# A list of token rows and gathered tiles for the sparse feed-forward layers, and one layer with its second weights resident

### Which function is being tuned?

```python
flat = layernorm(x).reshape(1792, 256)
gates = softmax(flat @ Wg)                      # 8 experts
top_i = top_k(gates, k)                         # k = 2, 2, 1
for each expert e:
    rows = tokens that chose e                  # layer 1: the first 448
    y[rows] += gate * (act(rows_of_flat @ W1[e] + b1[e]) @ W2[e] + b2[e])
x = x + y
```

### What does the change do?

The token table `slots_in`, its zero fill and the scatters go. `route` stores the normalised tokens in order in a DRAM table `tokens` (ScalarE issues it, four transfers) and builds a list on the chip, `rows_of`: for each tile, lane by lane, the number of the token that belongs there. The list is a product of two one-hot tables that VectorE writes and TensorE multiplies and sums. The tile stages gather their rows by that list with an indirect transfer of GpSimd. `route` also works in four groups instead of two, with statistics and normalisation interleaved, and waits for its constants later; this holds for layer 3's `route` too. Layer 0 gets a tile stage of its own, `resident_tiles`: all eight `w2` and the biases stay in on-chip memory (`w2` loaded during `route`), only `w1` is loaded per tile, the loop over tiles is unrolled, and TensorE, ScalarE and VectorE each read the expert's number into a register and address `w2`, `b1` and `b2` by it.

```diff
@@ load_start
-            pool.memset(core.held["zeros"][:, :, :], 0.0).then_inc(core.filled_sem, 1)
...
-            sp.wait_ge(core.filled_sem, 1)
-            for r in range(core.slots_in.shape[0] // (B * T)):
-                sp.dma_start(core.slots_in[r * B * T:(r + 1) * B * T, :].rearrange("(t b) d -> t b d", b=B),
-                             core.held["zeros"][:, :, :]).then_inc(core.zeroed_sem, 16)
@@ route
-        GROUPS, GB = 2, B // 2
+        GROUPS, GB = 4, B // 4
...
-                if tile:
-
-                    for k in range(topk):
-                        pool.wait_ge(slots_ready.sem, slots_ready.at(k + 1))
-                        for b in range(B):
-                            pool.indirect_dma_start(
-                                out=slots[:, :],
-                                out_offset=bass.IndirectOffsetOnAxis(ap=core.slot_in[:, k, b:b + 1], axis=0),
-                                in_=h_all[:, b, :], in_offset=None).then_inc(scattered.sem, 16)
-                    pool.wait_ge(scattered.sem, scattered.at(16 * B * topk))
...
+                    for k in range(topk):
+                        for b in range(B):
+                            if b % (B // 2) == 0:
+
+                                pe.wait_ge(hot_ready.sem, hot_ready.at(2 * k + b // (B // 2) + 1))
+                            ins = pe.matmul(psI[0:CW, 0:NI], hot[b // (B // 2)][:, b % (B // 2), :], listed[k][:, b, :],
+                                            start=(k + b == 0), stop=(k == topk - 1 and b == B - 1))
...
+                    if tile and b % GB == GB - 1:
+
+                        g = b // GB
+                        act.wait_ge(normed_ready.sem, normed_ready.at(b + 1))
+                        act.dma_start(core.tokens[g * GB * T:(g + 1) * GB * T, :].rearrange("(b t) d -> t b d", t=T),
+                                      h_all[:, g * GB:(g + 1) * GB, :]).then_inc(tokens_stored.sem, 16)
...
-                v.wait_ge(weights.sem, weights.at(16 * len(loads)))
...
+                statistics(0)
+                statistics(1)
+                normalise(0)
+                statistics(2)
+                normalise(1)
+                statistics(3)
+                normalise(2)
+                normalise(3)
+
+                v.wait_ge(weights.sem, weights.at(16 * len(loads)))
...
+                        v.tensor_tensor(listed[k][:, :, :], of_list(to[:, :]),
+                                        at_list[:, 0:NI].unsqueeze(1).broadcast_to([T, B, NI]), ALU.is_ge)
+                        v.drain()
+                        v.tensor_reduce(row[:, :], listed[k][:, :, :], AX, ALU.add)
+                        v.drain()
+                        v.tensor_scalar(row[:, :], row[:, :], -1.0, float(CW), ALU.add, ALU.mult)
+                        v.drain()
+                        v.tensor_tensor(lane[:, :], to[:, :], row[:, :], ALU.subtract)
+                        v.tensor_tensor(listed[k][:, :, :], of_list(row[:, :]),
+                                        at_list[:, 0:NI].unsqueeze(1).broadcast_to([T, B, NI]), ALU.is_equal)
+                        v.drain()
+                        v.tensor_tensor(listed[k][:, :, :], listed[k][:, :, :], of_list(ids[:, :]), ALU.mult)
+                        for half in range(2):
...
+                            v.tensor_tensor(hot[half][:, :, :], lane[:, hs].unsqueeze(2).broadcast_to([T, B // 2, CW]),
+                                            lanes[:, :].unsqueeze(1).broadcast_to([T, B // 2, CW]), ALU.is_equal)\
+                                .then_inc(hot_ready.sem, 1)
...
+                    v.tensor_copy(core.rows_of[0:CW, 0:NI], psI[0:CW, 0:NI])
@@ resident_tiles, new (counters, ScalarE's xT and the store left out)
+        def expert_of(engine, t):
+            return engine.value_load(core.eid[0:1, t:t + 1], min_val=0, max_val=E - 1)
...
+                def load(t):
+                    e = expert_of(sp, t)
+                    if t >= 2:
+
+                        sp.wait_ge(h_made.sem, h_made.at(F * (t - 1)))
+                    sp.dma_start(w1[t % 2][:, :, :], w["w1"][bass.ds(e, 1)].rearrange("a p k f -> p (a k) f"))\
+                        .then_inc(w_here[t % 2].sem, 16)
...
+                    pool.indirect_dma_start(
+                        out=xs[t % 2][:, :], out_offset=None, in_=core.tokens[:, :],
+                        in_offset=bass.IndirectOffsetOnAxis(ap=core.rows_of[0:tile, t:t + 1], axis=0))\
+                        .then_inc(rows_here[t % 2].sem, 16)
...
+                pe.wait_ge(all_weights.sem, all_weights.at(16 * E))
+                for t in range(NT):
+
+                    pe.wait_ge(xT_taken.sem, xT_taken.at(t + 1))
+                    pe.wait_ge(w_here[t % 2].sem, w_here[t % 2].at(16 * (t // 2 + 1)))
+                    for f in range(F):
+
+                        pe.wait_ge(h_taken.sem, h_taken.at(F * t + (f - 3)))
+                        for k in range(DC):
+                            ins = pe.matmul(psH[f % 4][:, 0:tile], w1[t % 2][:, k, f * P:(f + 1) * P],
+                                            xT[:, k, :], start=(k == 0), stop=(k == DC - 1))
+                        ins.then_inc(h_made.sem, 1)
+                        if f == 3:
+                            e = expert_of(pe, t)
+                    if t + 1 < NT:
+                        turn(t + 1)
+
+                    pe.wait_ge(y_taken.sem, y_taken.at(t - 1))
+                    for f in range(F):
+
+                        pe.wait_ge(h_taken.sem, h_taken.at(F * t + (f + 1)))
+                        ins = pe.matmul(psY[t % 2][0:tile, 0:D], hidden[:, f, :],
+                                        w2[:, bass.ds(e, 1), f, :].rearrange("p a d -> p (a d)"),
+                                        start=(f == 0), stop=(f == F - 1))
+                    ins.then_inc(y_made.sem, 1)
...
+                    e = expert_of(act, t)
+                    for f in range(F):
+
+                        act.wait_ge(h_made.sem, h_made.at(F * t + (f + 1)))
+                        act.activation(hidden[:, f, :], psH[f % 4][:, 0:tile], func,
+                                       bias=b1[:, bass.ds(e, 1), f:f + 1].rearrange("p a f -> p (a f)"))\
+                            .then_inc(h_taken.sem, 1)
...
+                    dve.tensor_tensor(ys[t % 2][:, :], psY[t % 2][0:tile, 0:D],
+                                      b2[:, bass.ds(e, 1), :].rearrange("p a d -> p (a d)"), ALU.add)\
+                        .then_inc(y_taken.sem, 1)
@@ expert_tiles (layers 1 and 2)
-                    sp.dma_start(xs[t.par][:, :, :], rows(slots_in, t)).then_inc(x_here[t.par].sem, 16)
...
+                    for c in range(CH):
+                        pool.indirect_dma_start(
+                            out=xs[t % 2][:, c, :], out_offset=None, in_=core.tokens[:, :],
+                            in_offset=bass.IndirectOffsetOnAxis(ap=core.rows_of[0:CW, t * CH + c:t * CH + c + 1], axis=0))\
+                            .then_inc(rows_here[t % 2].sem, 16)
```

More of the change, by code:

```diff
@@ L1059, in route @@
     M = -(-B * T // tile) if tile else 0
-    slots = core.slots_in
+    CH = -(-tile // P) if tile else 0
+    CW = tile // CH if tile else 0
+    NI = NT * CH
     ctx = ExitStack()
@@ L1078, in route @@
         at_expert = sb("at_expert", [T, E])
-        m1, m2, i1, i2, total, kept, place = (sb(n, [T, B]) for n in ("m1", "m2", "i1", "i2", "total", "kept", "place"))
+        m1, m2, i1, i2, total, kept = (sb(n, [T, B]) for n in ("m1", "m2", "i1", "i2", "total", "kept"))
         if affine:
@@ L1094, in route @@
             spare = sb("spare", [T, topk, B])
+            place = [sb(f"place{k}", [T, B]) for k in range(topk)]
+            ids, at_list, lanes = sb("ids", [T, B]), sb("at_list", [T, NI + 1]), sb("lanes", [T, CW])
+            row, lane = (sb(n, [T, B]) for n in ("row", "lane"))
+            listed = [sb(f"listed{k}", [T, B, NI]) for k in range(topk)]
+            hot = [sb(f"hot{i}", [T, B // 2, CW]) for i in range(2)]
+            hot_read = core.counter("taken_O")
         weights = core.counter("weights")
@@ L1102, in route @@
         to_count, counted = core.counter("setup_done"), core.counter("cums")
-        slots_ready = core.counter("o_ready")
-        scattered = core.counter("scattered")
+        hot_ready = core.counter("o_ready")
+        tokens_stored = core.counter("tokens_stored")
+        next_here = core.counter("wide_weights")
         loads = [(wg, w["wg"])]
@@ L1112, in route @@
             loads += [(upto, core.consts["upto"]), (keepgoing, core.consts["keepgoing"].partition_broadcast(T)),
-                      (spare, core.consts["spare"][:, 0:topk, :])]
+                      (spare, core.consts["spare"][:, 0:topk, :]), (ids, core.consts["ids"]),
+                      (at_list, core.consts[f"at_list{CW}"][0:NI + 1].partition_broadcast(T)),
+                      (lanes, core.consts["lanes"][0:CW].partition_broadcast(T))]
             if how == "cap":
@@ L1156, in _ @@
```

(160 more changed lines are left out.)

30 lines of the change are left out of this document (14 added, 16 removed).

### Where does the old version spend its time?

The page is one execution under the profiler, slowest core; times in us unless marked ns, Lnnn a source line. Parts: engine busy times, 40 slices in busy tenths (PEclk is TensorE's granted clock), DMA queues, the critical chain, the costliest instruction groups (busy, mean ns, idle before and its releaser), DMA issues. The chain is left out here.

```text
span 3703.1 us, 62003 instructions
## 1 busy us (share of the span) xinstructions
PE 3152.0 (85%) x22206; PEld 2606.9 (70%) x22206; DVE 1554.8 (42%) x3515; ACT 1537.1 (42%) x4385; POOL 1248.5 (34%) x1366
## 2 busy tenths in 40 slices
PE   2888836997978828979999999759699999996998
PEld 1777735886756625657888888648578888875998
DVE  2777740002556620024444444300344444444776
ACT  1555512433346612215555555324255555552222
POOL 0000021001200030016777776410177777673111
PEclk9999967999989958989999999779899999996999
DMA  6565506884200024310000000168200000000000
GB/s 183 124 142 132 124 25 244 309 298 163 66 13 1 1 84 145 114 38 14 15 15 15 15 15 6 48 223 297 85 12 13 16 12 12 11 1 18 26 27 29
DMA packets 155601, 289.87 MB, mean 78 GB/s; under 512 B 53244, under 2 KB 127128, under 8 KB 137496
## 3 DMA queue, kind: packets, MB, share of 16 engines
q1 hardware_dynamic: 147672, 268.16, 23.4%
q0 software_dynamic: 7680, 18.36, 1.7%
HBM read 241.11 MB, written 45.35 MB: 77 GB/s over the span
## 5 line engine op out<-in xcount | busy, mean ns | idle before, releaser
L720 POOL TENSOR_SCALAR L_probs<-L_probs,L_inverse 112x375 f32<-112x375 f32 x512 | 648.7, 1267 | 118.1 <-issue 118.1
L866 DVE TENSOR_REDUCE L_negmax<-bank 112x1 f32<-112x375 f32 x768 | 394.5, 541 | 451.0 <-PE bank L479 376.4
L678 ACT ACTIVATE L_probs<-bank,L_negmax 112x375 f32<-112x375 f32 x768 | 434.5, 571 | 202.5 <-DVE L_negmax L866 197.6
L506 PE MATMUL bank<-ident,L_probs 112*125 112x112 f32 x2304 | 399.3, 282 | 19.9 <-POOL L_probs L720 13.4
L506 PEld LDWEIGHTS bank<-ident,L_probs 112*125 112x125 f32 x2304 | 337.9, 189 | 92.3 <-issue 52.8
L718 POOL TENSOR_TENSOR L_inverse<-L_sums,neg_one 112x1 f32<-112x1 f32 x512 | 297.0, 580 | 147.2 <-ACT L_probs L678 146.7
L658 ACT ACTIVATE L_probsT<-bank 125x336 f32<-125x336 f32 x512 | 231.5, 452 | 250.8 <-PE bank L506 250.7
L640 ACT ACTIVATE v<-bank 125x512 f32<-125x512 f32 x192 | 114.8, 598 | 267.7 <-PE bank L432 267.7
L706 POOL TENSOR_TENSOR L_stats<-L_stats,neg_half 112x1 f32<-112x1 f32 x48 | 26.9, 561 | 538.8 <-DVE L_stats L783 538.8
L521 PE MATMUL bank<-L_probsT,v 125*64 125x112 f32 x3072 | 207.2, 270 | 1.1 <-ACT L_probsT L658 1.1
L738 POOL DMA_INDIRECT L_got<-slots_out,slot_out x48 | 57.4, 1196 | 442.5 <-POOLq L1414 236.3
(11 more groups left out here) (287 smaller groups left out, 7128.3 us busy)
## 6 DMA issues: line engine op xcount, KB each, us to landing
L0t_w<-in_F_w SPq DMA_DIRECT2D x70, 1024.0 KB, 5.3
L2t_w<-in_F_w SPq DMA_DIRECT2D x42, 1024.0 KB, 5.3
L_keys<-spread_k SPq DMA_DIRECT2D x64, 376.0 KB, 6.5
L_ctxT<-in_ctxT SPq DMA_DIRECT2D x48, 375.0 KB, 3.4
L1t_w<-in_F_w SPq DMA_DIRECT2D x16, 1024.0 KB, 5.9
slots_in<-zeros SPq DMA_DIRECT2D x4, 1792.0 KB, 16.3
L_q<-spread_q SPq DMA_DIRECT2D x128, 56.0 KB, 2.2
spread_k<-L_k_hi SPq DMA_DIRECT2D x16, 376.0 KB, 2.5
```

The lines of the kernel that those rows point to most:

```text
L506: ins = pe.transpose(psT[h % len(psT)][0:SJ, j * T:(j + 1) * T], probs[h % NB][:, j * SJ:(j + 1) * SJ], core.ident[0:T, 0:T])
L678: act.activation(probs[e % NB][:, :], psS[e % 2][0:T, 0:S], ACT.Exp, bias=negmax[b.par][:, e:e + 1], accum_out=sums[b.par][:, e:e + 1]).th ...
L720: pool.tensor_scalar(probs[h % NB][:, :], probs[h % NB][:, :], inverse[b.par][:, h:h + 1], None, ALU.mult)\
L866: dve.tensor_reduce(negmax[b.par][:, h:h + 1], psS[h % 2][0:T, 0:S], AX, ALU.max, negate=True).then_inc(maxed.sem, 1)
```

### How long did it take before?

| what | value |
|---|---|
| profiled execution | 3704.95 us, span 3703.1 us |
| TensorE matmul busy, mean granted clock | 3152.0 us (85%), 0.931 |
| 500 to 531 us (layer 0, scores and choice) | PE 17.54 us, DVE 15.50 us, clock 0.50 |
| 531 to 576 us (layer 0, scatters) | PE 0.00, DVE 1.68, POOL 30.36 us, clock 0.50 |
| 1355 to 1400 us (layer 1, scatters) | PE 0.00, POOL 26.34 us, clock 0.50 |
| 2420 to 2440 us (layer 2, scatters) | PE 0.24, POOL 10.56 us, clock 0.50 |
| 600 to 700 us (layer 0, expert tiles) | PE 92.13 us, 302 GB/s, clock 0.97 |
| a VectorE reduction of 112x375 out of a bank | 0.54 us |
| a VectorE product of 128x896 | 1.09 us |

### What happened to the run time?

The kernel now needs 3.8% less time.

The changed kernel takes 3562.4 us (median of 4 runs, 3555.3 to 3569.8) against 3702.9 us (median of 4 runs of the kernel before, one more than the 3 behind 3704.24 us): a ratio of 0.9622, 95% interval 0.9600 to 0.9644, or 140 us less. The profiled execution took 3569.8 us (span 3567.9 us, granted clock 0.940), so the two traces account for 135 us of it.

What follows compares the result with a forecast made beforehand. The prediction took the changed stretches to be serial, so savings leave the span: 18 + 26 + 24 + 11 + 20 + 3 = 102 us, giving 3602 us, with 3575 to 3632 us holding it 8 times in 10.

Steps and rivals of the forecast that it cites:

- layer 0's expert tiles: Layer 0, TensorE the limit: halved weight traffic gives about 20 us, reads of the expert's number cost 17, net 3 us off.
- the routers up to the scores: Normalisation in all four routers: TensorE starts after half the statistics, VectorE no longer waits first for constants; 5 us each, 20 us.
- Start and scatters: Start without the zero fill: 18 us off; index list replacing the scatters in layers 0, 1, 2: 26, 24, 11 us off.
- TensorE's read of the expert's number: Layer 0's tiles: a stall of about half a microsecond per tile, from SyncE's 1.25 against 0.39 us, gives 17 us back.
- halving the traffic: Layer 0's tiles: halved traffic takes away most of 32.9 us of waits for weight loads over 35 tiles, about 20 us.
- The gathers of layers 1 and 2 "ahead of need": Tile stages of layers 1 and 2: the gathers run ahead of need; 0 us predicted.
- The way to the other side: Layer 0's 35 tiles: register-held addresses slow second-layer matmuls and activations by some 0.2 us, 110 to 170 us, near 3730 us.

### Why was the prediction wrong in size and right in direction?

The forecast was 3602 us (3575 to 3632 us); the time is 3562.4 us. It gave 102 us of gain where 140 us came, because one term of its sum, layer 0's expert tiles, was 31 us too small and a second, the routers up to the scores, 9 us too small. The other rows, attention that lasted 8 us longer in this profile among them, take 6 us back, and the median times lie 5 us further apart than the two profiles.

- **Main cause of the outcome.** The gain is work and waits that ran alone and are gone. The largest piece is GpSimd's scatters, issued one at a time about 1.25 us apart while the other engines were all but idle (TensorE 0.00 and VectorE 1.68 us busy in 45 us): 32, 32 and 16 of them in layers 0, 1 and 2. The index list does the same job in less time and saves 24.8, 25.2 and 12.2 us, together 62 us of the 135 us between the traces. Then come layer 0's expert tiles (34 us), the routers up to the scores (29 us) and the start (19.5 us).
- **Start and scatters: right.** The forecast took 18 us for the start without the zero fill and 26, 24 and 11 us for the three lists; the traces show 19.5, and 24.8, 25.2 and 12.2 us. Scaling VectorE's durations by elements worked: 0.74 us for 560 elements, about 1.2 us for 1024. The list matmuls overlap VectorE except for the last 6.0 us, where the forecast had 4 us.
- **Layer 0's tiles: the step that failed.** The forecast let the lighter traffic take back about 20 us, charged 17 us for TensorE's read of the expert's number, and left 3 us. Measured: 33.8 us. Both the price of the read and that of the waits were off.
- *The read costs nothing.* It was priced from SyncE's queue, where the transfer after such a read is issued about 0.9 us later. With the reads and the register-held addresses taken out of TensorE, ScalarE and VectorE, the tiles kept their 7.25 us and the kernel took 3562.2 us, the same as with them; with the read moved right ahead of its use the spacing was 7.25 us too.
- *The waits were worth more than their sum.* The profile before had 32.9 us of waits for loads, and the forecast took 20 us of them. 8.7 us of them stood ahead of the first matmul, where only 1.1 us was saved. The other 24.2 us all went, and the tiles gave 32.7 us after their first matmul. The 8.5 us on top are matmuls that ran slower before. Of seven waits of 1.96 to 2.54 us, two were followed by a slow stretch: ahead of 672.04 us TensorE waited 2.38 us, and the first layer that followed took 5.46 us instead of 3.73 us, at a granted clock of 0.68. Tiles without any wait were also 7.34 us apart before and 7.25 us after; why is open.
- *The reason was wrong too: it is not the traffic.* The forecast said "halving the traffic". With a second megabyte per tile loaded again into spare buffers and nobody waiting for it (325 GB/s), the tiles kept 7.25 us and the kernel took 3567.7 us, not different from the changed kernel's 3562.4 us. With TensorE also waiting for that megabyte at the head of each tile the tiles were 7.48 us apart. With layer 0's tiles back in the stage that loads w1, w2 and both biases for every tile it took 3585.7 us, 23 us more. With that stage, nothing resident, and only the wait for w2 and its bias moved from the head of the tile to their first use, in all three sparse layers, it took 3548.4 us, at 341 GB/s; layer 0's tiles then took 257.4 us from the first matmul to the last store, against 279.6 us with the wait at the head and 255.6 us with w2 resident. w2 and its bias could be issued only after the result of the tile two back was out. This left the bias, issued last, 5.4 us to the head of its tile, and it lands in 5.5 to 6.6 us. Keeping w2 resident removed that late load; a better placed wait does nearly the same.
- **Routers up to the scores: 20 us forecast, 28.6 us measured.** I took 5 us each; they gave 7.3, 6.7, 8.3 and 6.3 us. VectorE had been idle for the constants' loads 5.9, 6.5, 7.6 and 3.6 us in layers 0 to 3, together 23.6 us, and it now does its statistics in that time. That part alone is more than the forecast's 20 us. Some of it comes back, as TensorE in its turn now waits 1.3, 2.3 and 1.8 us for the constants in layers 0, 1 and 2. The interleaving of statistics and normalisation adds little in layer 0, since there TensorE, at the granted clock of 0.50 and 1.04 us per batch, sets the pace once it has begun.
- **The gathers of layers 1 and 2 "ahead of need": wrong for the first tile.** In layer 1 a tile takes four gathers, and eight are issued in a row. The transposes of the first tile began 13.2 us after its first gather, against 4.6 us after the plain transfer before. The stage lost 4.8 us there, and layer 2 lost 1.0 us.
- **The way to the other side** (register-held addresses slowing every matmul and activation by 0.2 us, up to 170 us more) did not come about. The activations take 367 ns as before, and 560 second-layer matmul records take 126.7 us in both kernels.
- **Left open.** With streamed weights but gathered rows, layer 0's tiles were 0.26 us closer together than in the kernel before (7.99 and 8.25 us). Layer 2's tiles were 8.29 us apart before and 7.65 to 8.12 us in six kernels that gather. Both point to a gain from taking the rows' loads off SyncE's queue, but the kernel before has one profile and the spread is as large as the difference, so it is not shown. No run took the scatters or the router's order apart; those amounts are read from the two traces, where nothing else ran beside them.

### What carries over to other kernels?

Look at when a load can be issued and where it is first used, before blaming bandwidth: one counter for all of a tile's loads, awaited at its head, makes the whole tile wait for the load issued last, though its data serve the second half. Splitting that wait gave 37 us here in three layers without a byte less of traffic, and in layer 0 alone about as much (22 us) as keeping half of its weights resident (24 us). A wait on TensorE costs its own length and at times slower matmuls behind it, so price removed waits in full. Do not carry the cost of a register read over from SyncE, where the next issue comes later by it, to TensorE, where these runs show nothing of it.

### What was not expected of the hardware?

After a read of an expert's number SyncE's next issue comes 1.25 us after the one before it, against 0.39 us without one, and the same read takes no visible time on TensorE, even directly ahead of its user (spacing 7.25 us with and without it). At 325 and 341 GB/s, with the 16 transfer engines busy 80 to 90% of the time and more, 1 MB loads still landed in 5.7 to 6.6 us, against 4.9 us at 184 GB/s: the latency grows, but the w1 loads, with 10.6 us of lead, did not show it.

After a wait of 2.4 us the granted clock was down, and after one of 2.5 us it was not. Windows of the kernel before (busy time of PE, PEld, DVE, ACT, POOL, then the granted clock, the DMA share and GB/s):

```profile
664.00:669.50 5.50, 5.50 (x36) 4.89 (x35) 0.00 (x0) 2.32 (x8) 0.00 (x0) 1.00 0.92 245
669.70:672.00 2.30, 0.00 (x0) 0.00 (x0) 0.42 (x1) 0.00 (x0) 0.00 (x0) 1.00 1.05 398
672.00:677.40 5.40, 5.36 (x33) 5.37 (x34) 0.00 (x0) 2.51 (x7) 0.00 (x0) 0.68 0.78 306
...
750.20:752.70 2.50, 0.00 (x0) 0.00 (x0) 0.42 (x1) 0.00 (x0) 0.00 (x0) 1.00 0.94 368
752.70:758.10 5.40, 5.38 (x41) 5.23 (x42) 0.00 (x0) 3.27 (x10) 0.00 (x0) 1.00 0.75 288
```

In the first three TensorE was busy at clock 1.00 (2.4 GHz), then idle for 2.3 us, and the next 5.4 us ran at 0.68 on average, a mix of the levels 1.2 and 2.4 GHz. In the last two it was idle for 2.5 us, and the next 5.4 us ran at 1.00. Of seven waits of 1.96 to 2.54 us in these tiles, those of 2.24 and 2.38 us were followed by a lower clock; the runs do not show what tells them apart. The Trainium skill, "Perfetto Trace Analysis", in its section "Matmul Optimizations", says that the matmul engine scales its power with utilization and that matmuls should run back to back; the window at 0.68 agrees, the one at 1.00 shows that a gap does not always cost clock.

A gather of 128 rows by GpSimd was slower at a stage's start than the plain transfer: 6.5 us from its issue (529.26 us) to the transposes (535.74 us), against 2.05 us (575.88 to 577.93 us) before. The broadcast biases and w1 were issued around the first gather, and the transfer engines moved 270 GB/s between its issue and the transposes; that this is why it was slow is not shown.
